# A graph-attention and mixture-of-experts block on one core, with the step orders of all five engines laid out anew

**Profile.** How to read it: one execution, slowest core, us unless ns; L and a number is a source line. 1 busy time by engine, 2 the same in 40 slices (tenths; PEclk the granted TensorE clock), 3 DMA queues, 4 the chain that set the end, 5 groups by cost and what they waited for, 6 DMA issues and landing times. The chain is left out here.

```text
span 1567.2 us, 38948 instructions
## 1 busy us (share of the span) xinstructions
PE 1398.8 (89%) x10646; PEld 1001.1 (64%) x10646; DVE 1191.0 (76%) x3952; ACT 1090.1 (70%) x4326; POOL 943.8 (60%) x848
## 2 busy tenths in 40 slices
PE   5677888999999999999999999999999999888785
...
DVE  4457788878888888888888888888888887874432
ACT  4566667777887777777777878777777778754331
...
PEclk9666999999999999999999999999999999999887
...
## 3 DMA queue, kind: packets, MB, share of 16 engines
...
...
## 5 line engine op out<-in xcount | busy, mean ns | idle before, releaser
L634 POOL DMA_INDIRECT out<-ys,xt x264 | 421.4, 1596 | 283.1 <-DMA out<-ys,xt 199.3
L618 POOL DMA_INDIRECT routed<-fx,slot x256 | 266.4, 1041 | 138.1 <-DVE fx L1034 70.8
L1361 PE MATMUL bank<-w_s,hsT 128*128 (+1 forms) x1584 | 240.8, 289 | 26.3 <-ACT hsT L794 26.3
L1361 PEld LDWEIGHTS bank<-w_s,hsT 128*128 128x128 f32 (+1 forms) x1584 | 204.3, 195 | 69.8 <-ACT hsT L794 56.0
L1342 PE MATMUL bank<-w_s,xT 128*128 x528 | 211.8, 483 | 16.8 <-issue 11.3
L730 ACT ACTIVATE p<-ub,nm 128x128 f32<-128x128 f32 x512 | 198.7, 397 | 7.0 <-DVE nm L937 5.9
L1345 PE MATMUL bank<-w_s,xT 128*128 x528 | 200.0, 461 | 1.4 <-DVE hu L1123 1.4
L1115 DVE SCALAR_TENSOR_TENSOR hg<-sg,bank 128x341 f32<-128x341 f32 x264 | 133.6, 506 | 84.3 <-ACT sg L781 84.3
L781 ACT ACTIVATE sg<-bank,xt 128x341 f32<-128x341 f32 x264 | 146.0, 553 | 71.4 <-PE bank L1342 65.3
L741 ACT ACTIVATE p<-bank,nm 128x128 f32<-128x128 f32 x512 | 180.8, 372 | 7.9 <-DVE nm L943 6.3
L1158 PE MATMUL bank<-ident,p 128*128 128x128 f32 x1024 | 167.2, 290 | 13.0 <-ACT yU L767 4.9
...
## 6 DMA issues: line engine op xcount, KB each, us to landing
...
routed<-fx,slot POOLq DMA_INDIRECT x256
...
```

The lines of the kernel that those rows point to most:

```text
L618: pool.indirect_dma_start(routed, bass.IndirectOffsetOnAxis(slot[p][:, i:i + 1], 0), fx[p][:, i // GB, i % GB, :], None).then_inc(S[f"sc{p ...
L634: pool.indirect_dma_start(out_rows, bass.IndirectOffsetOnAxis(xt[r][:, C:C + 1].bitcast(I32), 0), ys[r][:], None, compute_op=ALU.add, **bo ...
L1361: last = pe.matmul(y_p[:, 0:C], hsT[r % 2][0:n, c, :], w2_e[c], start=c == 0, stop=c == 2)
```

**Timings so far.**

| what | value |
|---|---|
| time, median of 3 | 1569.83 us (1568.92 to 1570.31) |
| the profiled execution | 1569.04 us, its span 1567.2 us |
| mean granted TensorE clock | 0.957 |
| TensorE busy | 1398.8 us (89%) |
| VectorE busy | 1191.0 us (76%) |
| ScalarE busy | 1090.1 us (70%) |
| POOL busy | 943.8 us (60%) |

**Computes.**

```python
x = x + gnn(layernorm(x), adj)   # 4 heads, e = leaky_relu(a_src + a_dst), masked softmax, alpha @ h
x = x + ffn(layernorm(x))        # the block below
# ffn(x): h = rmsnorm(x, ln1); q, k, v = rope(h@wq), rope(h@wk), h@wv   (4 heads, 2 key/value heads)
#   x = x + (causal_softmax(q@k/sqrt(32)) @ v) @ wo
#   flat = rmsnorm(x, ln2); probs = softmax(flat @ router)               (8 experts)
#   top 2 of probs, scaled to sum 1, give weights
#   out = sum over experts e of weights[:, e] * (silu(flat@w1[e]) * (flat@w3[e])) @ w2[e]   (hidden 341)
#   return x + out
```

**Patch.** The entries of FILLING, ORDER and DRAINING are permuted: every list of every body that has more than a few steps has a new order. No instruction, tile, semaphore or count is touched, and each engine still runs the same set of steps in each body. The steady lists in full, and FILLING's body 1 as a sample of the others:

```diff
 ORDER = {
     "pe": """
-        T.yT G.h F.x.7 T.wo F.u.7 F.t.6 G.st T.f G.p1.0 F.d.6 A.hN E.x.0 T.lg G.p1.1 T.lt E.u.0 A.q E.x.1 F.t.7 T.rank G.o1.0 E.u.1 F.d.7 G.v1.0
-        E.t.0 E.x.2 G.p1.2 G.o1.1 E.d.0 E.u.2 G.v1.1 E.t.1 A.k E.x.3 E.d.1 G.p1.3 E.u.3 E.t.2 G.o1.2 A.s2.0 E.x.4 E.d.2 G.v1.2 E.u.4 E.t.3 A.o2.0
-        E.x.5 G.o1.3 A.v2.0 E.u.5 A.s2.1 G.v1.3 E.d.3 A.o2.1 E.t.4 E.x.6 G.ot A.v2.1 E.d.4 A.o2.2 E.u.6 A.v2.2 E.t.5 A.o2.3 E.d.5 A.v2.3""".split(),
+        T.yT G.h F.x.7 T.wo F.t.6 F.u.7 T.f G.st F.d.6 G.p1.0 E.x.0 T.lg A.hN E.u.0 T.lt F.t.7 G.p1.1 A.q T.rank G.o1.0 F.d.7 E.x.1 G.p1.2 E.u.1
+        G.v1.0 E.x.2 E.t.0 G.o1.1 E.u.2 E.d.0 G.v1.1 A.k E.t.1 G.p1.3 E.x.3 E.d.1 E.u.3 E.t.2 G.o1.2 A.s2.0 G.v1.2 E.x.4 E.d.2 E.u.4 G.o1.3 A.o2.0
+        E.t.3 E.x.5 G.v1.3 A.v2.0 E.u.5 A.s2.1 A.o2.1 E.d.3 E.x.6 A.v2.1 E.t.4 G.ot A.o2.2 E.d.4 E.u.6 A.v2.2 E.t.5 A.o2.3 E.d.5 A.v2.3""".split(),
     "act": """
-        F.x.7 G.h F.u.7 F.t.6 G.st T.f E.x.0 T.lt A.hN T.wo E.u.0 G.p1.0 E.x.1 A.v T.lg E.u.1 F.t.7 G.o1.0 G.p1.1 E.x.2 G.v1.0 E.t.0 G.o1.1 E.u.2
-        E.t.1 A.kk E.x.3 G.v1.1 G.p1.2 E.u.3 E.t.2 G.o1.2 G.p1.3 E.x.4 A.s2.0 E.u.4 G.v1.2 A.o2.0 E.x.5 A.s2.1 E.t.3 A.v2.0 E.u.5 G.o1.3 G.v1.3
-        A.s2.2 A.o2.1 E.t.4 E.x.6 A.v2.1 A.s2.3 A.o2.2 E.u.6 A.v2.2 E.t.5 A.o2.3 A.v2.3""".split(),
+        F.x.7 G.h F.t.6 F.u.7 G.st T.f E.x.0 T.wo T.lt A.hN E.u.0 F.t.7 G.p1.0 A.v G.o1.0 E.x.1 T.lg E.u.1 G.p1.1 G.v1.0 E.x.2 G.o1.1 E.t.0 E.u.2
+        G.v1.1 A.kk E.t.1 E.x.3 G.p1.2 E.u.3 E.t.2 G.o1.2 G.p1.3 E.x.4 G.v1.2 A.s2.0 E.u.4 G.o1.3 A.o2.0 E.x.5 A.s2.1 G.v1.3 E.t.3 A.v2.0 E.u.5
+        A.o2.1 A.s2.2 A.v2.1 E.t.4 E.x.6 A.o2.2 A.s2.3 E.u.6 A.v2.2 E.t.5 A.o2.3 A.v2.3""".split(),
     "dve": """
-        T.id T.yT N.nx T.wo G.sp F.u.7 A.z F.g.7 G.c.0 F.d.6 G.p1.0 G.c.1 T.lg E.u.0 G.p1.1 E.g.0 T.le T.rank T.lw E.u.1 F.d.7 E.g.1 A.q E.d.0 G.c.2
-        E.u.2 G.p1.2 E.g.2 E.d.1 G.c.3 A.kk G.p1.3 E.u.3 A.s2.0 E.g.3 A.s2.1 E.d.2 E.u.4 E.g.4 T.tab A.s2.2 E.d.3 E.u.5 E.g.5 A.s2.3 G.ot E.d.4 A.rb
-        E.u.6 E.g.6 M.na E.d.5""".split(),
+        T.yT N.nx T.wo G.sp F.u.7 A.z F.d.6 T.id G.c.0 F.g.7 G.p1.0 T.lg E.u.0 G.c.1 E.g.0 T.le T.rank G.p1.1 T.lw E.u.1 F.d.7 E.g.1 A.q E.d.0 G.c.2
+        E.u.2 G.p1.2 E.g.2 G.c.3 E.d.1 A.kk G.p1.3 E.u.3 A.s2.0 E.g.3 A.s2.1 E.d.2 E.u.4 E.g.4 T.tab A.s2.2 E.u.5 A.s2.3 E.d.3 E.g.5 G.ot E.d.4 A.rb
+        M.na E.u.6 E.d.5 E.g.6""".split(),
     "pool": """
-        T.ms T.bs F.s.6 T.sc.0 F.s.7 T.sc.1 T.sc.2 E.s.0 T.sc.3 E.s.1 E.s.2 T.sc.4 N.nx T.sc.5 G.ot T.sc.6 E.s.3 T.sc.7 M.na E.s.4 E.s.5""".split(),
+        T.bs T.ms F.s.6 T.sc.0 T.sc.1 F.s.7 T.sc.2 T.sc.3 E.s.0 T.sc.4 T.sc.5 E.s.1 N.nx E.s.2 T.sc.6 T.sc.7 E.s.3 G.ot E.s.4 M.na E.s.5""".split(),
     "sp": """
-        F.l.7 N.nx T.fx E.l.0 E.l.3 E.l.1 E.l.5 E.l.2 E.l.4 E.l.6 T.f""".split(),
+        F.l.7 N.nx E.l.0 E.l.1 T.f E.l.3 T.fx E.l.2 E.l.4 E.l.6 E.l.5""".split(),
 }
...
     {
         "pe": """
-            G.h A.hN G.st A.q A.k G.p1.0 A.s2.0 G.p1.1 A.o2.0 A.s2.1 A.v2.0 G.o1.0 G.p1.2 G.v1.0 G.p1.3 A.o2.1 G.o1.1 G.v1.1 G.o1.2 A.v2.1 A.o2.2
-            G.v1.2 G.o1.3 A.v2.2 G.v1.3 A.o2.3 G.ot A.v2.3""".split(),
+            G.h A.hN G.st G.p1.0 G.p1.1 A.q G.p1.2 G.o1.0 G.p1.3 G.v1.0 G.o1.1 A.k A.s2.0 G.v1.1 A.o2.0 A.s2.1 A.v2.0 G.o1.2 A.o2.1 G.v1.2 A.v2.1
+            G.o1.3 A.o2.2 A.v2.2 G.v1.3 A.o2.3 G.ot A.v2.3""".split(),
         "act": """
-            G.h A.hN A.v G.st A.kk A.s2.0 A.s2.1 A.o2.0 G.p1.0 G.o1.0 A.v2.0 G.p1.1 G.v1.0 A.s2.2 G.o1.1 G.p1.2 G.v1.1 A.o2.1 G.o1.2 A.v2.1 G.p1.3
-            G.v1.2 A.o2.2 A.s2.3 G.o1.3 A.v2.2 G.v1.3 A.o2.3 A.v2.3""".split(),
+            G.h A.hN G.st G.p1.0 A.v G.o1.0 G.p1.1 G.v1.0 A.kk G.o1.1 G.p1.2 A.s2.0 A.s2.1 G.v1.1 A.o2.0 G.p1.3 A.v2.0 G.o1.2 A.o2.1 A.s2.2 G.v1.2
+            A.v2.1 A.s2.3 A.o2.2 G.o1.3 A.v2.2 G.v1.3 A.o2.3 A.v2.3""".split(),
         "dve": """
-            G.sp A.q A.kk A.s2.0 A.s2.1 G.c.0 G.p1.0 G.c.1 G.p1.1 N.nx A.s2.2 G.c.2 A.z G.c.3 G.p1.2 G.p1.3 A.s2.3 A.rb G.ot M.na""".split(),
+            G.sp G.c.0 G.p1.0 G.c.1 G.p1.1 G.c.2 A.q G.p1.2 A.kk N.nx A.s2.0 G.c.3 A.s2.1 G.p1.3 A.z A.s2.2 A.s2.3 G.ot A.rb M.na""".split(),
...
```

More of the change, by code:

```diff
@@ L49 @@
         "pe": """
-            G.h G.st G.p1.0 G.p1.1 G.p1.2 G.o1.0 G.v1.0 G.p1.3 G.o1.1 G.v1.1 G.o1.2 G.v1.2 G.o1.3 G.v1.3 G.ot""".split(),
+            G.h G.st G.p1.0 G.p1.1 G.p1.2 G.o1.0 G.p1.3 G.v1.0 G.o1.1 G.v1.1 G.o1.2 G.v1.2 G.o1.3 G.v1.3 G.ot""".split(),
         "act": """
-            G.h G.st G.p1.0 G.o1.0 G.p1.1 G.v1.0 G.p1.2 G.o1.1 G.v1.1 G.p1.3 G.o1.2 G.v1.2 G.o1.3 G.v1.3""".split(),
+            G.h G.st G.p1.0 G.o1.0 G.p1.1 G.v1.0 G.p1.2 G.o1.1 G.p1.3 G.v1.1 G.o1.2 G.v1.2 G.o1.3 G.v1.3""".split(),
         "dve": """
-            G.sp G.c.0 G.p1.0 G.c.1 G.p1.1 G.c.2 G.p1.2 G.c.3 G.p1.3 N.nx G.ot M.na""".split(),
+            N.nx G.sp G.c.0 G.p1.0 G.c.1 G.p1.1 G.c.2 G.p1.2 G.c.3 G.p1.3 G.ot M.na""".split(),
         "pool": """
@@ L75 @@
         "pe": """
-            T.yT A.hN G.h T.wo A.q T.f G.st T.lg G.p1.0 T.lt G.p1.1 A.k T.rank A.s2.0 G.o1.0 G.p1.2 G.v1.0 A.o2.0 A.s2.1 G.o1.1 A.v2.0 G.p1.3 A.o2.1
-            G.v1.1 G.o1.2 A.v2.1 G.v1.2 A.o2.2 A.v2.2 G.o1.3 G.v1.3 A.o2.3 G.ot A.v2.3""".split(),
+            G.h A.hN T.yT A.q G.st T.wo G.p1.0 T.f G.p1.1 T.lg T.lt G.p1.2 A.k T.rank G.o1.0 G.p1.3 G.v1.0 A.s2.0 G.o1.1 A.o2.0 G.v1.1 A.s2.1 G.o1.2
+            A.v2.0 G.v1.2 A.o2.1 G.o1.3 A.v2.1 G.v1.3 A.o2.2 G.ot A.v2.2 A.o2.3 A.v2.3""".split(),
         "act": """
-            A.hN G.h A.v T.f G.st T.lt A.kk G.p1.0 T.wo G.o1.0 A.s2.0 A.s2.1 G.p1.1 G.v1.0 A.o2.0 T.lg G.o1.1 A.v2.0 G.p1.2 G.v1.1 A.o2.1 A.s2.2
-            A.v2.1 G.o1.2 G.p1.3 G.v1.2 A.o2.2 A.s2.3 G.o1.3 A.v2.2 G.v1.3 A.o2.3 T.rank A.v2.3""".split(),
+            A.hN G.h G.st A.v T.wo T.f T.lt T.rank G.p1.0 A.kk G.o1.0 G.p1.1 G.v1.0 G.p1.2 T.lg A.s2.0 G.o1.1 A.s2.1 G.v1.1 A.o2.0 G.p1.3 G.o1.2
+            A.v2.0 A.s2.2 G.v1.2 A.o2.1 G.o1.3 A.v2.1 A.s2.3 G.v1.3 A.o2.2 A.v2.2 A.o2.3 A.v2.3""".split(),
         "dve": """
-            T.yT G.sp T.wo A.q G.c.0 T.lg G.p1.0 A.kk T.rank T.id G.c.1 A.s2.0 A.s2.1 T.le G.p1.1 G.c.2 G.p1.2 A.s2.2 A.s2.3 T.lw N.nx G.c.3 G.p1.3
-            G.ot A.z A.rb M.na""".split(),
+            T.yT G.sp A.z T.wo G.c.0 A.q G.c.1 G.p1.0 T.lg T.id G.c.2 A.kk G.p1.1 G.p1.2 T.rank G.c.3 T.le A.s2.0 A.s2.1 T.lw N.nx G.p1.3 A.s2.2
+            A.s2.3 G.ot A.rb M.na""".split(),
         "pool": """
@@ L86 @@
         "sp": """
-            T.fx N.nx T.f""".split(),
+            N.nx T.fx T.f""".split(),
     },
@@ L90 @@
         "pe": """
-            G.h T.yT A.hN T.wo G.st G.p1.0 G.p1.1 T.f A.q G.p1.2 T.lg G.o1.0 A.k T.lt G.v1.0 G.p1.3 T.rank G.o1.1 A.s2.0 G.v1.1 A.o2.0 G.o1.2 A.v2.0
-            G.v1.2 A.s2.1 G.o1.3 A.o2.1 G.v1.3 A.v2.1 G.ot A.o2.2 A.v2.2 A.o2.3 A.v2.3""".split(),
+            G.h T.yT A.hN T.wo A.q T.f T.lg G.st G.p1.0 A.k T.lt G.p1.1 G.p1.2 G.o1.0 G.v1.0 T.rank G.p1.3 G.o1.1 A.s2.0 G.v1.1 G.o1.2 A.o2.0 A.s2.1
+            A.v2.0 G.v1.2 A.o2.1 G.o1.3 A.v2.1 G.v1.3 G.ot A.o2.2 A.v2.2 A.o2.3 A.v2.3""".split(),
         "act": """
-            G.h G.st A.hN T.wo A.v T.f G.p1.0 G.p1.1 T.lt A.kk G.o1.0 G.v1.0 T.lg G.o1.1 G.p1.2 A.s2.0 G.v1.1 A.s2.1 G.o1.2 A.o2.0 G.p1.3 G.v1.2
-            A.v2.0 G.o1.3 A.o2.1 G.v1.3 A.s2.2 A.v2.1 A.s2.3 A.o2.2 A.v2.2 A.o2.3 A.v2.3""".split(),
+            G.h A.hN A.v T.f G.st T.wo T.lt G.p1.0 G.p1.1 G.o1.0 A.kk T.lg G.v1.0 G.o1.1 G.p1.2 G.v1.1 A.s2.0 A.s2.1 A.o2.0 G.o1.2 G.p1.3 A.v2.0
+            G.v1.2 A.s2.2 A.o2.1 G.o1.3 A.v2.1 G.v1.3 A.s2.3 A.o2.2 A.v2.2 A.o2.3 A.v2.3""".split(),
         "dve": """
-            T.yT G.sp N.nx T.wo G.c.0 G.p1.0 G.c.1 T.id G.p1.1 A.q G.c.2 G.p1.2 T.lg T.le A.kk T.rank T.lw A.s2.0 A.s2.1 G.c.3 A.z G.p1.3 T.tab
-            A.s2.2 A.s2.3 G.ot M.na A.rb""".split(),
+            T.yT G.sp N.nx T.wo A.z A.q G.c.0 G.p1.0 G.c.1 T.id G.p1.1 A.kk G.c.2 T.lg T.le G.p1.2 T.rank T.lw A.s2.0 A.s2.1 G.c.3 G.p1.3 A.s2.2
+            T.tab A.s2.3 G.ot A.rb M.na""".split(),
         "pool": """
-            T.ms T.bs T.sc.0 T.sc.1 T.sc.2 N.nx T.sc.3 T.sc.4 T.sc.5 G.ot T.sc.6 T.sc.7 M.na""".split(),
+            T.ms T.sc.0 T.sc.1 T.bs T.sc.2 T.sc.3 N.nx T.sc.4 T.sc.5 G.ot T.sc.6 T.sc.7 M.na""".split(),
         "sp": """
-            N.nx T.f T.fx""".split(),
+            N.nx T.fx T.f""".split(),
     },
@@ L105 @@
         "pe": """
-            T.yT G.h T.wo T.f A.hN E.x.0 G.st E.u.0 G.p1.0 A.q E.t.0 E.x.1 G.p1.1 T.lg E.u.1 E.d.0 A.k T.lt E.x.2 G.o1.0 E.u.2 T.rank E.t.1 E.x.3
-            G.v1.0 E.d.1 A.s2.0 E.t.2 E.u.3 E.d.2 G.p1.2 G.o1.1 A.o2.0 G.p1.3 A.v2.0 E.t.3 E.x.4 A.s2.1 E.u.4 A.o2.1 E.x.5 E.d.3 G.v1.1 A.v2.1 E.t.4
-            E.u.5 G.o1.2 A.o2.2 A.v2.2 G.v1.2 E.x.6 E.d.4 G.o1.3 E.u.6 G.v1.3 E.t.5 G.ot A.o2.3 E.d.5 A.v2.3""".split(),
+            G.h T.yT A.hN T.wo G.st A.q T.f E.x.0 E.u.0 G.p1.0 T.lg A.k T.lt E.x.1 E.t.0 G.p1.1 E.u.1 E.d.0 G.o1.0 G.p1.2 G.v1.0 T.rank A.s2.0 E.x.2
@@ L109 @@
```

(77 more changed lines are left out.)

59 lines of the change are left out of this document (30 added, 29 removed).

**Estimate beforehand.** The prediction took TensorE to bound the steady passes, with only its idle time to be won. Its terms, 17.8 - 6 + 1, gave about 12 us off 1569.8, so 1558 us, range 1546 to 1572.

**Effect.** Change in run time: +2.6%.

| | before | after |
|---|---|---|
| time, median | 1570.07 us (4 runs, 1568.92 to 1572.25) | 1607.79 us (4 runs, 1605.62 to 1615.21) |
| ratio to before, 95% interval | | 1.0257, 1.0219 to 1.0296 |
| profiled execution, its span | 1569.04, 1567.2 us | 1605.62, 1603.8 us |
| mean granted TensorE clock | 0.957 | 0.955 |
| TensorE / VectorE / ScalarE busy | 1398.8 / 1191.0 / 1090.1 us | 1397.5 / 1229.0 / 1086.3 us |

The instructions are the same 38,948, but VectorE is busy 38 us longer. The steady passes account for 25 x (44.65 - 42.98) = 41.8 us; the rest of the span moved by some -5 us.

The account below looks back on a forecast made before the run.

Parts of the forecast that it names:

- That TensorE bounds the steady passes, and only its idle time can be won: In the 25 steady passes TensorE's work stays as it is; only its idle time, at most some 50 us, can be won.
- That TensorE no longer waits ahead of the w2 product of expert tile 7 (F.d.7) for hsT: In each steady pass, the down product's wait on the second copy of hsT should go: 25 x 0.71 = 17.8 us.
- The issue gap ahead of the first expert product (E.u.0): On TensorE, a gap of 0.39 us, 8.6 us in 22 times, hangs on loading the expert's number and stays.
- That ScalarE's later copy for expert tile 1 (E.x.1), and tile 0's gating behind the routing step T.lg, give back 6 us: In the steady passes, later xT on ScalarE and later gating on VectorE cost 0.25 us a pass, 6 us.
- That the first and last bodies bring 1 us: The first and last bodies, laid out anew in both directions, gain 0 to 3 us, 1 us as the middle.
- The sum, 12 us faster: Whole kernel: 17.8 - 6 + 1, about 12 us off 1569.8, so 1558 us; chance of over 0.2% faster 0.70.
- The strongest way to a slower kernel: ScalarE's four squares ahead of T.lt delay routing by 0.4 us a pass beyond the gain: 10 us, 1580 us.

**Why the prediction was wrong.**

The main cause of the measured loss, outright: the new POOL list starts the add bs = x1 + fx (step T.bs) while VectorE splits the scores into bf16 parts (step G.sp). The add stretches one of the 0.2 us instructions of the split to between 1.0 and 2.5 us in nearly every steady pass, and TensorE waits 1.7 us a pass for the result. Letting that one add wait for the split, with every order of the changed kernel kept, took the time from 1607.79 to 1565.79 us.

**That TensorE bounds the steady passes, and only its idle time can be won.** Right as a reading of the kernel before: 4.4 to 4.9% idle, 2.06 us a pass. But the same share says nothing of how much can be lost. The idle time rose to 3.33 us a pass, about 32 us of the steady loss. The busy time rose by 0.4 us a pass, 10 us, while the granted clock of the three stretches was 0.97 to 0.99. With the one add held back that clock was 1.00 and the busy time 40.9 us a pass, as before the change. Nor was idle time all that could be won, as the kernel that took 1554.75 us shows (below).

**That TensorE no longer waits ahead of the w2 product of expert tile 7 (F.d.7) for hsT, its input that ScalarE copies, worth 17.8 us.** The wait did go: 16.3 us over 23 passes before, it is not among TensorE's waits after. It did not bring its 17.8 us, as waits elsewhere took its place, even in the kernel that took 1554.75 us. The issue gap ahead of the first expert product (E.u.0), 8.6 us in all, which I said would stay, is gone too.

**That ScalarE's later copy for expert tile 1 (E.x.1), and tile 0's gating behind the routing step T.lg, give back 6 us.** TensorE waits for hg, a product of the gating, 10.1 us over 22 passes after, 0.46 us a pass where I had put 0.25 for everything. Undersized, by an amount that doesn't matter beside the main cause.

**That the first and last bodies bring 1 us.** Not resolved. The part of the span up to body 5's add took 249.2 us before and 244.8 us after, but among profiles with the same first lists it ranges from 240.5 to 249.2 us (old lists) and from 244.8 to 248.8 us (new lists).

**The sum, 12 us faster.** This is the step that failed. It has terms for the lists of TensorE, ScalarE and VectorE (17.8 - 6 + 1, which is 12.8), takes the instructions at the durations that they had before, and puts POOL's new list at nothing without a reason. POOL's reordering changed the durations of VectorE's instructions: the first three of the split took 48.8 us over the steady passes in place of 15.1, and TensorE waited 34.0 us for the result.

With both of POOL's big adds moved, T.bs behind the step T.ms again and the add x1 = xs + og (G.ot) one step earlier, and all other new lists kept, the kernel took 1554.75 us, 0.9922 of before (0.9894 to 0.9950). That is the 12 us forecast, but not in the way that was forecast, so the match is in part luck. The prediction let TensorE win idle time and held its work fixed. In that kernel the idle time was 2.21 us a pass, 0.15 more than before, with a wait of 24.2 us for hu, the gated product of an expert tile; the pass got shorter because TensorE was busy 40.3 us of it in place of 40.9. Why its busy time fell stays open. The granted clock was 0.99 to 1.00 in both kernels.

With T.ms put back ahead of T.bs and the add x1 left late, the time was 0.9998 of before. Three things set that kernel apart from the one with both moves. The add x1 still overlapped VectorE's copy riE (1.3 us each on average in place of 0.43). The loads of the next group, which start when that add is done, still came about 1 us late. And T.bs fell on a routing subtraction on VectorE, 23.5 us over the steady passes against 5.1. Moving the add x1 took all three away, and no run separates them.

**The strongest way to a slower kernel, ScalarE's four squares ahead of the routing step T.lt, 1580 us.** Not what happened. The kernel that took 1554.75 us has the same ScalarE list, squares and all.

That the late load was the cause would have been the obvious reading of the profile after: VectorE waits 21.4 us for it over 22 passes. It was not. With that wait unchanged at 21.9 us, but the add T.bs held back, the loss was gone; and with the load made early and T.bs left where it was, the kernel took 1643.67 us, the slowest of all, since the four subtractions of A.z on VectorE then took 3.4 us in place of 1.1 beside the add and the scatter ahead of it. They stand ahead of hu, for which TensorE waited 69.9 us.

The Trainium skill, in SBUF — State Buffer, section "Who interferes with whom", states a rule that bears on this. VectorE and GpSimd (POOL) share one pair of SBUF ports. A VectorE cast, copy or scalar operation in its two-port mode contends with a GpSimd instruction for it, and one with two inputs in SBUF contends with a GpSimd instruction that reads SBUF. The one that comes second is blocked until the first is done. The traces agree in that the cast of 0.18 us beside an add on POOL took 2.01 us and ended within 0.1 us of it. A copy out of PSUM (0.69 us, in the kernel before with T.bs first) and a reduction (0.69 us, in the kernel with both swaps) kept their length beside the add. That the blocked one came second is not borne out by the starts in the records: the cast of 2.01 us starts 0.21 us ahead of the add. The routing subtraction, with T.ms put back, does start second: 0.26 us behind the add, and it ends 0.06 us behind it. No run here shows the ports themselves.
